# Sums of equal destinations: added tile by tile inside the edge stage, from the last tile to the first, in place of column scans behind it

### What does this kernel compute?

```python
src = src[_o]; dst = dst[_o]                 # _o = argsort(dst): 25000 edges, 100000 nodes
Hj = H[src]
feat = concatenate([Hj, edge_attr], axis=-1)
h = gelu(feat @ W1 + b1, approximate=False)
m = h @ W2 + b2
agg = segment_sum(m, dst, num_segments=H.shape[0])
x = H + agg
mu = mean(x); var = mean((x - mu) ** 2)
return (x - mu) * rsqrt(var + EPS) * gamma + beta
```

### What was edited?

The edge stage takes its chunks from the last to the first. Two turns behind a chunk's first step, when its GELU is done, VectorE adds to each of its seven tiles, from the last to the first, the tile that follows it, multiplied by `next`. Each of these additions reads what the one before it wrote, and waits for it on a semaphore. The last matmul and the copy of `extra` move to the end of the edge stage, and the call of `running_sums` falls away there. The other calls of `running_sums`, in the first network, stay.

```diff
+        def place(c):
+            return c * -G + (C - 1) * G
+
         @block.gpsimd
         def _(gp):
             gp.wait_ge(cleared, 1)
-            for t in range(T):
-                if t >= G:
-                    gp.wait_ge(big_in[t % G], 16 * (t // G))
+            for n in range(T):
+                t = place(n // G) + n % G
+                if n >= G:
+                    gp.wait_ge(big_in[n % G], 16 * (n // G))
                 gp.indirect_dma_start(out=big[:, t, 0:D], out_offset=None, in_=B["mixed_m"],
...
+            def add_next(c):
+
+                dve.wait_ge(active, c + 1)
+                for g in reversed(range(G)):
+                    at, after = bass.ds(place(c) + g, 1), bass.ds(place(c) + (g + 1), 1)
+                    fin.after(nc.vector.scalar_tensor_tensor(
+                        out=row(big[:, at, 0:130]), in0=row(big[:, after, 0:130]), scalar=next_same[:, at],
+                        in1=row(big[:, at, 0:130]), op0=ALU.mult, op1=ALU.add))
+
             def body(c, pair, slot, live):
-                new, old = live
+                new, old, oldest = live
...
                 if old:
                     result_row(c - 1, 1 - slot)
+                if oldest:
+                    add_next(c - 2)
                 if new:
                     dve.wait_ge(clipped, c + 1)
...
-                        rows = big[:, bass.ds(c * G + first, n), 0:D]
+                        rows = big[:, bass.ds(place(c) + first, n), 0:D]
...
-            turns(dve, C, 1, body, [(fin, 2)])
+            turns(dve, C, 2, body, [(fin, 9)])
+            dve.sem_inc(last_sum, 1)
+            dve.wait_ge(extra_up, 1)
+            nc.vector.tensor_copy(B["orders"]["d"]["extra"][:, :], ps[0][:, 0:W])
 
         @block.tensor
...
             over_chunks(pe, body)
+            pe.wait_ge(last_sum, 1)
+            nc.tensor.matmul(ps[0][:, 0:W], B["orders"]["d"]["from_later"][:, :], big[:, 0, :], start=True, stop=True)\
+              .then_inc(extra_up, 1)
...
-                    rows = big[:, bass.ds(c * G - G, G), 0:D]
-                    nc.scalar.activation(rows, rows, ACT.Gelu)
+                    rows = big[:, bass.ds(place(c - 1), G), 0:D]
+                    nc.scalar.activation(rows, rows, ACT.Gelu).then_inc(active, 1)
...
-    running_sums(nc, B, "d", None, "su_")
```

More of the change, by code:

```diff
@@ L1820, in edge_network @@
         big_in = [sem(f"big{n}") for n in range(G)]
-        attr = B["attr"]
+        attr, next_same = B["attr"], B["orders"]["d"]["next"]
+        active, last_sum, extra_up = (sem(n) for n in ("active", "last_sum", "extra_up"))
         piece = [sb(f"piece{n}", [P, 4 * G]) for n in range(2)]
@@ L1851, in rows_of @@
                     wait(sp, x_free, c - 1)
-                    sp.dma_start(xs[slot][:, :, :], table[:, bass.ds(c * G, G), :]).then_inc(x_in[slot], 16)
+                    sp.dma_start(xs[slot][:, :, :], table[:, bass.ds(place(c), G), :]).then_inc(x_in[slot], 16)
                 if old:
                     sp.wait_ge(y_up, c - 1)
-                    sp.dma_start(table[:, bass.ds(c * G - 2 * G, G), :], ys[slot][:, :, :]).then_inc(y_stored[slot], 16)
+                    sp.dma_start(table[:, bass.ds(place(c - 2), G), :], ys[slot][:, :, :]).then_inc(y_stored[slot], 16)
             turns(sp, C, 2, rows_of)
@@ L1865, in _ @@
             nc.vector.memset(big[:, 0:T, 129], 1.0).then_inc(cleared, 1)
-            nc.vector.tensor_copy(piece[0][:, :], attr[:, 0:G, :].rearrange("p g k -> p (g k)")).then_inc(sliced, 1)
+            nc.vector.tensor_copy(piece[0][:, :], attr[:, place(0):T, :].rearrange("p g k -> p (g k)")).then_inc(sliced, 1)
             dve.wait_ge(sliced, 1)
@@ L1884, in body @@
                         nc.vector.tensor_copy(piece[slot][:, :].rearrange("p (g k) -> p g k", k=4),
-                                              attr[:, bass.ds(c * G, G), :]).then_inc(sliced, 1)
+                                              attr[:, bass.ds(place(c), G), :]).then_inc(sliced, 1)
                     wait(dve, y_stored[slot], pair * 16)
```

### What does the profiler show before the change?

One profiled execution on the slowest core, in us unless ns is written; L12 is line 12 of the kernel. 1 busy time (PEld: TensorE's weight loads), 2 busy tenths in 40 slices (PEclk: granted clock), 3 DMA queues, 4 the chain that ended last, 5 costly groups with the idle time before them and its releaser, 6 DMA issues. The chain is left out here.

```text
span 4098.8 us, 39494 instructions
## 1 busy us (share of the span) xinstructions
PE 1049.1 (26%) x3174; PEld 660.7 (16%) x3174; DVE 3191.8 (78%) x13787; ACT 1841.8 (45%) x7050; POOL 2359.4 (58%) x2372
## 2 busy tenths in 40 slices
PE   0010220002320553333300330044344243122221
PEld 0000110001100452111100110043333111022221
DVE  7867982648958998999849992888788587788775
ACT  0001553106742224777620771276666488055553
POOL 7744754765661004777730665267777676167776
PEclk9999655555655655666655665566666555555555
DMA  2212540034430112444303442022222344234332
GB/s 57 62 44 82 169 149 20 1 130 121 136 97 0 46 55 87 121 121 121 97 13 139 132 130 59 11 89 90 95 94 89 111 150 138 23 69 74 75 73 49
DMA packets 131745, 350.66 MB, mean 86 GB/s; under 512 B 49390, under 2 KB 53103, under 8 KB 129849
## 3 DMA queue, kind: packets, MB, share of 16 engines
q0 software_dynamic: 75264, 127.10, 14.9%
q1 hardware_dynamic: 52736, 204.73, 13.8%
q10 hardware_dynamic: 3640, 17.92, 1.2%
HBM read 183.43 MB, written 169.17 MB: 86 GB/s over the span
## 5 line engine op out<-in xcount | busy, mean ns | idle before, releaser
L1180 POOL DMA_INDIRECT big<-sums,s_dstart_i x392 | 374.0, 954 | 353.3 <-POOLq L1102 136.3
L1018 POOL DMA_INDIRECT big<-hidden,src_start_i x196 | 187.7, 957 | 381.3 <-POOLq L1257 321.8
L973 DVE TENSOR_TENSOR_SCAN big<-psum,big 128x99 f32<-128x99 f32 x1300 | 331.6, 338 | 35.2 <-ACT big L947 34.9
L2104 POOL DMA_INDIRECT v_y<-mixed,dst_start_i x196 | 187.9, 959 | 153.6 <-POOLq L925 87.4
L1144 POOL DMA_INDIRECT back<-record,edge_of x196 | 190.1, 970 | 146.5 <-SPq L1038 68.8
L1778 POOL DMA_INDIRECT g_x<-in_x,s_gather x196 | 196.2, 1001 | 133.0 <-POOLq L925 71.2
L849 POOL DMA_INDIRECT gd_ring<-in_x,dst_gather x196 | 187.2, 955 | 137.5 <-issue 97.0
L1797 POOL DMA_INDIRECT out_rows<-g_result,s_scatter x196 | 219.3, 1119 | 76.8 <-issue 58.3
L1797 POOL DMA_INDIRECT out_rows<-v_result,d_scatter x196 | 197.4, 1007 | 76.6 <-issue 57.3
L1839 POOL DMA_INDIRECT big<-mixed_m,src_start_i x196 | 191.0, 975 | 76.2 <-issue 59.4
L592 POOL DMA_INDIRECT big<-in_x,src_gather x196 | 190.9, 974 | 67.3 <-issue 56.1
(11 more groups left out here) (496 smaller groups left out, 6507.3 us busy)
## 6 DMA issues: line engine op xcount, KB each, us to landing
sums<-big SPq DMA_DIRECT2D x14, 1848.0 KB
zn_x<-in_x SPq DMA_DIRECT2D x34, 625.0 KB
out_rows<-zn_result SPq DMA_DIRECT2D x34, 625.0 KB
zc_x<-in_x SPq DMA_DIRECT2D x32, 625.0 KB
out_rows<-zc_result SPq DMA_DIRECT2D x32, 625.0 KB
hidden<-h_hid SPq DMA_DIRECT2D x28, 462.0 KB, 2.5
x_dst<-gd_ring SPq DMA_DIRECT2D x28, 448.0 KB, 5.1
mixed<-g_y SPq DMA_DIRECT2D x28, 448.0 KB
```

What stands on the lines that cost most here:

```text
L973: nc.vector.tensor_tensor_scan(column, goes_on, column, 0.0, ALU.mult, ALU.add).then_inc(summed, 1)
L1018: gp.indirect_dma_start(out=big[:, t, :], out_offset=None, in_=B["hidden"], in_offset=bass.IndirectOffsetOnAxis(ap=B["src_start_i"][:, t:t ...
L1180: gp.indirect_dma_start(out=big[:, t, :], out_offset=None, in_=B["sums"][layer], in_offset=bass.IndirectOffsetOnAxis(ap=B["s_dstart_i"][:, ...
L2104: gp.indirect_dma_start(out=ys[c % 2][:, g, :], out_offset=None, in_=B["mixed"], in_offset=bass.IndirectOffsetOnAxis(ap=B["dst_start_i"][: ...
```

### How long did it take before?

| what | value |
|---|---|
| median of 3 runs | 4101.83 us (4095.76 to 4103.68) |
| the profiled execution's own time | 4100.47 us |
| its span | 4098.8 us |
| VectorE (DVE) busy | 3191.8 us (78%) |
| ScalarE (ACT) busy | 1841.8 us (45%) |
| GpSimd (POOL) busy | 2359.4 us (58%) |
| edge stage, first to last load of the other table used by VectorE (L1890) | 3222.1 to 3466.7 us |

### Faster or slower?

Slower: a run takes 0.94% more time than it did.

The changed kernel takes 4139.3 us (median of 4, 4138.87 to 4142.8) against 4102.76 us for the kernel before beside it: a ratio of 1.0094, with a 95% interval of 1.0078 to 1.0110. It is 36.5 us slower. The span of the profiled execution grew from 4098.8 to 4137.2 us, by 38.4 us.

A forecast was written before the change was run, and what follows sets the result against it. The prediction took the edge stage to be bound by a ring between VectorE and ScalarE. 28 groups of additions cost 101 us, the barrier and scans save 74: +27 us, so 4129 us, range 4103 to 4168.

The forecast's parts named there:

- The ring: Edge stage: VectorE and ScalarE wait on each other, 9.02 us a turn; additions between scaling and next sum lengthen 26 turns.
- The term for the link: Each chained addition in the edge stage: about 0.50 us including 0.15 us gap; seven with own wait 3.6 us.
- The two groups at the end: Of 28 groups of seven additions, the two behind the last edge-stage turn, priced like the others at 3.6 us each.
- The step that failed: Behind the edge stage: from the last scaling to the first instruction after the scans, barrier and 260 scans go, 73.8 us.
- The other side as the prediction named it: Edge-stage additions: addresses and waits hide behind the running addition, links cost 0.34 us, some fill gaps; 4093 us; faster 0.07.

### Why was the prediction right, and where its terms were off?

The forecast was slower, 4129 us with a range of 4103 to 4168; measured were 4139.3 us.

- **The ring was read rightly.** The prediction said that a turn is a ring between VectorE and ScalarE, and that additions between the scaling and the next sum lengthen every turn in full. They do: a turn grew from 9.02 to 13.08 us, and VectorE's idle time for ScalarE's root stayed at 0.70 us, so nothing of them was absorbed. GpSimd's gathers did not wait: their last one starts at 3464.6 us, while the stage runs on to 3583 us.
- **The main cause of the slower time** is that the seven additions of a turn are a chain, in which each waits for the one before. A link takes 0.535 us, of which VectorE stands still for 0.18. With the gap at the head a turn grew by 4.00 us, 26 turns by 104.0 us, and the scans with their phase gave back only 64.8. When the same additions read a tile that none of them writes (which leaves the sums out), seven took 1.94 us in place of 3.56, and the kernel took 4095.5 us: the chain alone costs 44.2 us of the edge stage (351.5 us with it, 307.3 without), more than the whole loss. When the chain was kept but woven between seven independent operations, the stage grew by only 59.6 us (247.5 to 307.1), and the kernel took 4093.8 us. Both are 0.1% below the kernel before (ratios 0.9988 and 0.9986, with the upper ends of their intervals at 0.9998 and 0.9996). VectorE's busy time, 3191.8 us before and 3193.0 after, shows only part of this price. The stage gained 39.2 us of waits (28.1 between links, 11.1 at the heads of groups, of which 8.1 are there without a chain too). But an addition that the next one waits for also counts as busy for its full 0.35 us, where the next could have started after 0.265: without the chain VectorE was busy for 3180.0 us, 13 us less.
- **The term for the link was mis-sized.** The prediction took a gap of 0.15 us, hence a link of 0.50 and a group of 3.6 us; 26 groups came to 93.6 us where 104.0 were measured. The gap between links is 0.18 us, and the head of each group has 0.41 us. When the chain kept its waits but every group worked on the same seven tiles, whose addresses are constants, the link fell to 0.39 us, the head's gap to 0.15, and the kernel to 4105.6 us, 0.14% above the kernel before: setting computed addresses behind the wait makes 30.9 of the 104.0 us.
- **The Trainium skill on the wait.** Its page "Vector Engine (DVE) Microarchitecture Reference", section "Instruction fetch and dispatch (NX sequencer)", says that an instruction's semaphore wait comes before its opcode is even read. This case's traces agree as far as they go: in the changed kernel an address-setting instruction carries the wait; it starts 0.04 us after the addition before has ended and takes 0.09 us, the next addition starts 0.05 us later (3350.12, 3350.22, 3350.27), and the link is 0.535 us. With constant addresses the addition itself carries the wait, and the link is 0.39 us.
- **The two groups at the end** were priced at 7.2 us and took 5.42 us, as they stand in straight code, where addresses are constants: 0.39 us a link.
- **The step that failed** is the barrier that was counted as saved. The prediction counted 73.8 us as gone, a barrier among them. But two exits stood there, an idle 7.02 us behind the edge stage and 1.16 us behind the scans. What fell away is the scans' phase; the edge stage still has its exit, an idle 4.70 us, so 3.5 us of the saving were not there (4.70 - 1.16).
- **Together:** 27 + 10.4 (turns) - 1.8 (end) + 3.5 (exit) = 39 us, against 38.4 us in the spans.
- **The order of the tiles is not the cause.** With the tiles taken backwards and the scans left in place, the kernel took 4096.4 us, a ratio of 0.9993 (0.9983 to 1.0002).
- **The other side as the prediction named it** was that addresses and waits hide behind the running addition, 4093 us. In the change they do not: 0.18 us of standing still is left in each link. They did hide when an independent operation stood between two links; that kernel took 4093.8 us, close to the number named, but by another way.

### What carries over to other kernels?

A step that must wait for the one before it costs its full latency and whatever the program does behind the wait, so price a chain by the distance from start to start of such links (0.535 us here) and not by the distance of additions that wait for nothing (0.265 us). Put independent operations of the same engine between the links; here that alone took back 45 us. When a phase is merged into another, ask which of the two exits remains before both are counted as saved.

### What did the runs show of the hardware?

- One and the same addition of 128x130 numbers on VectorE took 0.265 us from start to start without a wait (1.94 us for seven), 0.39 us when it waited for its predecessor (2.70 us for seven), and 0.535 us when it did so and its addresses came from a loop counter. Computed addresses cost nothing visible where no wait stood before them.
- The Trainium skill, page "VectorE: DVE Perf Modes", section "The DRAIN you can't avoid", gives eight copies in a row the same 13.88 us with a semaphore after each and with one after the last only, and says that the semaphore costs nothing extra there. For this case's addition it is otherwise: 0.39 us a link with a wait on the one before and 0.265 us without, for the same operation in the same loop (between these two runs the addresses changed as well, from constant to computed, which can only have favoured the waiting one). The measurement decides here.
